# Adding two biases by a product on TensorE instead of a pass on VectorE, in an attention and expert kernel

## The edit

The bias divided by the factor is kept as three bf16 rows of a tile of 128 partitions (partitions 0, 64 and 96: the high part, what the first leaves, what the second leaves). A column one_of has ones in those three partitions and zeros elsewhere. One more product, of one_of broadcast and the tile of rows, is accumulated on PE into the bank of the projection and of the values. DVE then does a single operation from the bank, times the factor, written as int8: a pass of 192 columns per tile and two passes of 2 x 192 columns per quad are no longer there. The rows are made on DVE among the constants.

```diff
+                link(dve.memset(one_of[:, :], 0.0))
+                for p in (0, 64, 96):
+                    link(dve.memset(one_of[p:p + 1, :], 1.0))
+                for full, factor, rows_ in ((pB, pA, p_rows), (vB, vA, v_rows)):
+                    link(dve.reciprocal(pr[:, :], factor[:, :]))
+                    link(dve.tensor_tensor(full[:, :], full[:, :], pr[:, :], ALU.mult))
+                    link(dve.tensor_copy(rows_[:, :], full[:, :]))
+                    for p in (64, 96):
+                        link(dve.tensor_tensor(full[p:128, :], full[p:128, :], rows_[p:128, :], ALU.subtract))
+                        link(dve.tensor_copy(rows_[p:128, :], full[p:128, :]))
+                dve.sem_inc(s["bias_rows"], 1)
...
-            def scale_v(q, h, at, bank=v_ps):
+            def quant_v(q, h, at, bank=v_ps):
                 dve.wait_ge(s["xr_filled"], at + 1)
-                dve.wait_ge(s["v_8"], 2 * q + h)
-                dve.tensor_tensor(vacc[0:MAIN], bank, vA[0:MAIN, :].unsqueeze(1).broadcast_to([MAIN, 2, C]),
-                                  ALU.mult).then_inc(s["xr_drained"], 1)
-
-            def quant_v(q, h, at):
-                dve.wait_ge(s["xr_drained"], at + 1)
                 if q:
                     dve.wait_ge(s["v_cast"], 4 * q + (2 * h - 2))
-                dve.tensor_tensor(v8[0:MAIN, 2 * h:2 * h + 2, :], vacc[0:MAIN],
-                                  vB[0:MAIN, :].unsqueeze(1).broadcast_to([MAIN, 2, C]), ALU.add).then_inc(s["v_8"], 1)
+                dve.tensor_tensor(v8[0:MAIN, 2 * h:2 * h + 2, :], bank, vA[0:MAIN, :].unsqueeze(1).broadcast_to([MAIN, 2, C]),
+                                  ALU.mult).then_inc(s["xr_drained"], 1)
...
                     dve.wait_ge(s["proj_ready"], n - 2)
-                    dve.tensor_tensor(pr[:, :], proj_ps, pA[:, :], ALU.mult).then_inc(s["pr_a"], 1)
+                    if st >= 4:
+                        dve.wait_ge(s["resid"], n - 3)
+                    dve.tensor_tensor(pr8[:, :], proj_ps, pA[:, :], ALU.mult).then_inc(s["pr_a"], 1)
...
-                    scale_v(q + 1, 0, fill(st, "v", 0))
+                    quant_v(q + 1, 0, fill(st, "v", 0))
...
-                if 3 <= st < NT + 3:
-                    dve.wait_ge(s["pr_a"], n - 2)
-                    dve.tensor_tensor(pr8[:, :], pr[:, :], pB[:, :], ALU.add).then_inc(s["pr_b"], 1)
...
                 if nxt and i == 2:
-                    quant_v(q + 1, 0, fill(st, "v", 0))
-                    scale_v(q + 1, 1, fill(st, "v", 1))
+                    quant_v(q + 1, 1, fill(st, "v", 1))
...
-                if nxt and i == 2:
-                    quant_v(q + 1, 1, fill(st, "v", 1))
...
                     for kind, W in enumerate((WA, WA, WD)):
-                        ins = pe.matmul(bank[:, b, :], xT[:, kind, MAIN * i:MAIN * i + MAIN], W[:, 768:768 + C], start=kind == 0, stop=kind == 2)
+                        pe.matmul(bank[:, b, :], xT[:, kind, MAIN * i:MAIN * i + MAIN], W[:, 768:768 + C], start=kind == 0, stop=False)
+                    ins = pe.matmul(bank[:, b, :], one_of[:, :].broadcast_to([128, MAIN]), v_rows, start=False, stop=True)
...
                     for c in range(HC):
-                        ins = pe.matmul(proj_ps, oq[:, 128 * c:128 * c + 128], WpT[:, c, :],
-                                        start=c == 0, stop=c == HC - 1)
+                        pe.matmul(proj_ps, oq[:, 128 * c:128 * c + 128], WpT[:, c, :], start=c == 0, stop=False)
+                    ins = pe.matmul(proj_ps, one_of[:, :].broadcast_to([128, 128]), p_rows[:, :], start=False, stop=True)
```

More of the change, by code:

```diff
@@ L102, in audio_tower @@
         v8 = carve([4, C], I8, 1)
-        vacc = carve([2, C], F32, 4)
+        used[0] += 2 * C
         row_0 = carve([3, ROW], F16, 2)
@@ L171, in audio_tower @@
         pB = sb("pB", [128, C], F32)
+        p_rows = sb("p_rows", [128, C], BF16)
+        v_rows = pB[:, 0:C // 2].bitcast(BF16)
+        one_of = sb("one_of", [128, 1], BF16)
         fs = sb("fs", [128, 2], F32)
@@ L285, in audio_tower @@
             scored score_ready diag_ready bcast tied ranked picked gathered evac_x stat_a stat_b var1 root1
-            norm1 high1 low1 pool_steps xT_tail xr_filled xr_drained qk_cast v_8 v_cast
+            norm1 high1 low1 pool_steps xT_tail xr_filled xr_drained qk_cast bias_rows v_cast
             scores_ready u_ready max_ready w_ready g_ready rho_ready pow_ready sq_ready e_ready
             sum_ready sum1_ready ln_ready y_ready ratio_ready rb_ready p_ready pT_ready pTs_ready o_ready
-            o8_ready oq_ready proj_ready pr_a pr_b resid stats2
+            o8_ready oq_ready proj_ready pr_a resid stats2
             dve_chain root2 var2 ssq2 base_ready norm2 high2 low2 tT_drained ter_copied coeffs
@@ L626, in send_row, with cast_v @@
                                         oob_is_err=False).then_inc(row_sent[q % 3], 16)
-            def cast_v(q, r, h):
-                pool.wait_ge(s["v_8"], 2 * q + (h + 1))
+            def cast_v(q, r, h, at):
+                pool.wait_ge(s["xr_drained"], at + 1)
                 settled()
@@ L666, in slot @@
                     if i == 2:
-                        cast_v(q + 1, rn, 0)
-                        cast_v(q + 1, rn, 1)
+                        cast_v(q + 1, rn, 0, fill(st, "v", 0))
+                        cast_v(q + 1, rn, 1, fill(st, "v", 1))
                 if i == 2 and st // 3 + 2 < NQ:
@@ L1108, in _ @@
             for h in range(2):
-                scale_v(0, h, 9 + h, v_first[h])
-                quant_v(0, h, 9 + h)
-                dve.wait_ge(s["v_8"], h + 1)
+                quant_v(0, h, 9 + h, v_first[h])
+                dve.wait_ge(s["xr_drained"], 10 + h)
                 for b in range(2):
@@ L1283, in slot @@
                 if 3 <= st < NT + 3:
-                    dve.wait_ge(s["pr_b"], n - 2)
+                    dve.wait_ge(s["pr_a"], n - 2)
                     dve.scalar_tensor_tensor(xsel[:, m, :], pr8[:, :], sc[:, 4:5], xsel[:, m, :], ALU.mult,
                                              ALU.add).then_inc(s["resid"], 1)
-                if nxt and i == 2:
-                    quant_v(q + 1, 1, fill(st, "v", 1))
                 if quad_at(st, TURN) is not None:
@@ L1525, in _ @@
             pe.wait_ge(s["xr_drained"], 9)
+            pe.wait_ge(s["bias_rows"], 1)
             project_v(0, 0, 9, v_first[0])
```

## The program it belongs to

```python
h = take the 88 best scored of 125 tokens, in each of 32 batches   # (32, 88, 192)
# quantised attention on layernorm(h)
x @ fq_weight(w_qkv, sw_qkv).T + b_qkv        # then fq_act(., s_a1): clip(round(. / s) + 128, 0, 255)
...                                           # scores, an integer softmax by powers of two, o = attn @ v
o = o @ fq_weight(w_proj, sw_proj).T + b_proj
h = h + fq_act(o, s_a3)
h = h + experts(layernorm(h))                 # 16 experts, the best 4 for each token
```

## Baseline

| what | value |
|---|---|
| time, median of 3 (lowest to highest) | 822.89 us (820.53 to 824.03) |
| profiled execution, own time / span | 821.59 us / 819.8 us |
| DVE busy | 617.3 us (75%) |
| ACT busy | 546.3 us (67%) |
| POOL busy | 435.3 us (53%) |
| PE busy | 424.9 us (52%) |
| granted TensorE clock, mean | 0.693 of full |

### Profiler output for the unedited kernel

How to read it: one execution, slowest core, us unless ns; L and a number is a source line. 1 busy time by engine, 2 the same in 40 slices (tenths; PEclk the granted TensorE clock), 3 DMA queues, 4 the chain that set the end, 5 groups by cost and what they waited for, 6 DMA issues and landing times. The chain is left out here.

```text
span 819.8 us, 16017 instructions
## 1 busy us (share of the span) xinstructions
PE 424.9 (52%) x4141; PEld 279.7 (34%) x4142; DVE 617.3 (75%) x1844; ACT 546.3 (67%) x914; POOL 435.3 (53%) x542
## 2 busy tenths in 40 slices
PE   0377554544546354454533221198788788788400
PEld 0122222232323233232322211176556566565300
DVE  3686578899999979989797854676767657676378
ACT  0224399999998979989797621677677666776300
POOL 9443252828366684848758666425454554545500
PEclk9989655555555555555555555599999999999855
DMA  8579999696102020120000111223233332322095
GB/s 181 47 165 320 318 321 294 191 294 179 29 2 82 33 78 20 42 59 33 24 33 20 42 56 61 86 82 105 85 114 90 89 94 71 107 85 60 1 374 193
DMA packets 102400, 93.47 MB, mean 114 GB/s; under 512 B 14822, under 2 KB 96493, under 8 KB 102338
## 3 DMA queue, kind: packets, MB, share of 16 engines
q1 hardware_dynamic: 88938, 72.87, 32.3%
q0 software_dynamic: 10272, 17.70, 6.3%
q10 hardware_dynamic: 3128, 2.16, 0.9%
HBM read 35.21 MB, written 61.24 MB: 118 GB/s over the span
## 5 line engine op out<-in xcount | busy, mean ns | idle before, releaser
L688 POOL DMA_INDIRECT expert_rows<-stage,dest x118 | 119.3, 1011 | 131.0 <-DVE dest L1422 67.8
L624 POOL DMA_INDIRECT region<-rows,slots x60 | 64.1, 1068 | 22.1 <-issue 14.3
L1387 DVE TENSOR_SCALAR arena<-pP 64x256 f32<-64x256 f32 x59 | 25.2, 426 | 56.9 <-remote 38.1
L539 POOL TENSOR_TENSOR w1s<-stage,w1s 128x384 f16<-128x384 f32 (+8 forms) x72 | 62.4, 866 | 6.8 <-ACT w1s L750 1.7
L1713 PE MATMUL pX<-w2s,stage 128*128 x472 | 57.0, 249 | 10.1 <-issue 5.4
L1494 PE MATMUL pX<-arena,WA 128*128 128x384 f16 x86 | 35.0, 510 | 41.1 <-ACT arena L778 30.3
L1601 PE MATMUL pP<-idb,S_p 128*88 128x128 bf16 x192 | 25.8, 316 | 55.5 <-DVE S_p L1261 55.5
L922 ACT ACTIVATE stage<-arena 128x512 f16<-128x512 f32 x59 | 37.1, 629 | 18.3 <-DVE arena L1418 15.5
L653 POOL CAST oq<-o 128x384 bf16<-128x384 int8 x24 | 17.3, 720 | 59.4 <-ACT o L844 59.4
L1626 PE MATMUL pP<-WpT,oq 128*128 128x192 bf16 x72 | 15.3, 349 | 59.1 <-ACT pTs L869 56.8
L1713 PEld LDWEIGHTS pX<-w2s,stage 128*128 128x128 f16 x472 | 38.9, 98 | 19.6 <-issue 15.6
(11 more groups left out here) (369 smaller groups left out, 1740.8 us busy)
## 6 DMA issues: line engine op xcount, KB each, us to landing
region<-zrow SPq DMA_DIRECT2D x45, 800.0 KB
arena<-region SPq DMA_DIRECT2D x59, 200.0 KB
w1s<-expert_rows SPq DMA_DIRECT2D x16, 384.0 KB, 7.9
stage<-in_L_ffn_w_dram SPq DMA_DIRECT2D x24, 192.0 KB
stage<-in_L_ffn_w_dram SPq DMA_DIRECT2D x8, 384.0 KB
w2s<-expert_rows SPq DMA_DIRECT2D x8, 384.0 KB, 13.5
arena<-in_x_dram SPq DMA_DIRECT2D x4, 672.0 KB
expert_rows<-stage,dest POOLq DMA_INDIRECT x118
```

What stands on the lines that cost most here:

```text
L539: pool.tensor_tensor(ws[rows, min(kind + 1, 3), two, to:to + width], st[rows, :, at:at + width], ws[rows, kind, two, to:to + width], ALU.s ...
L624: pool.indirect_dma_start(region_rows, bass.IndirectOffsetOnAxis(ap=slots[q % 3][:, i, m:m + 1], axis=0), rows[q % 3][:, i, :].bitcast(I16 ...
L688: pool.indirect_dma_start(y_dram, bass.IndirectOffsetOnAxis(ap=dest[(st - 7) % 8][:, j:j + 1], axis=0), ysb[b][:, j, :], None, bounds_chec ...
```

## A guess before measuring

The prediction took DVE to bound most of a slot in the attention stage. From 822.9 us it took 10 us for the loop and its filling and added 7 us for new constants: about 820 us, between 812.0 and 827.5.

## Timing with the edit

Change in run time: +0.66%.

The changed kernel took 828.53 us (median of 10 runs, 826.15 to 829.30), the kernel before, run beside it, 822.08 us (median of 10, 820.53 to 826.03). The ratio is 1.0066, with a 95% interval of 1.0049 to 1.0084: slower by 5.4 us by the ratio, by 6.4 us by the medians. In a later set, on other executions, the same pair stood at 1.0092 (1.0065 to 1.0118). The profiled execution of the changed kernel took 830.31 us, with a span of 828.6 us.

The account below looks back on a forecast made before the run.

Parts of the forecast that it names:

- The constants: First stage, on DVE while PE waits for the ranks: making the bias rows adds its full time, 7 us.
- Their hardest term: Among the constants: a reciprocal of 192 columns takes about 1.4 us by columns, two of them 2.8 us.
- The return of the loop: Attention stage: passes taken from DVE shorten the loop and its filling by about 10 us.
- the filling: Before the attention loop: the first quad's two passes, no longer there, give 1 us.
- the last slots: End of the attention loop: they gain 0.4 us each, 4 us in all together with the slots i == 0.
- The seven slots where values are made (i == 2): Attention loop: a quad gains about 0.8 us there, 5 to 6 us over seven quads.
- The wait for the second half of the values: Slots i == 2: DVE arrives before PE has filled it; two more products end PE some 0.3 us later.
- The slots where the input is turned (i == 0) and the last three: Attention loop: these slots gain 0.4 us each, 4 us in all.
- The seven slots where queries and keys are made (i == 1): Attention loop: DVE already waits 0.76 us, set by PE and ACT; removing a 0.475 us pass gives nothing in six or seven.
- PE's extra products: Projection: they lie in PE's idle time; in the values, two more products end PE some 0.3 us later.
- The way to the other side: PE and ACT set more slots, loop returns only 3 us, constants cost 7 us or more: 827.5 us; slower by over 0.5%: 0.2.

## Afterwards

### Why the prediction was wrong

The prediction said about 820 us, 2.9 us faster, between 812.0 and 827.5 us: 10 us back from the attention stage and its filling, 7 us for the new constants. The kernel took 828.5 us, 6.4 us slower.

**The main cause is the building of the bias rows on VectorE (DVE), among the constants of the first stage, while TensorE (PE) waits for the ranks.** The building takes 7.5 us, 45.5 to 53.0 us of the trace, and nothing runs beside it that the path needs: PE's wait grew from 5.11 to 12.23 us. Put alone into the kernel before, with everything else as it was, it made it slower by 1.09% (0.76 to 1.42%), 8.9 us. Replaced by zeros in the changed kernel, it left a ratio of 1.0031 in place of 1.0066 and 1.0092.

**The constants** were forecast at 7 us, all of it added: right in size (7.5 us) and place. Their hardest term, a reciprocal of 192 columns at 1.4 us from rows of 4 and 24 columns, measured 1.35 us. Beside the two reciprocals the forecast counted ten operations where there are twelve; they took 3.7 us against 3.5 us, because the copies to bf16 took only 0.26 us. In the profiled execution another 1.6 us came on top: PE's work after the wait ran at half clock for some 9.5 us, and the way from there to the first normalisation took 30.4 us in place of 28.8 us. The longer wait doesn't explain that: in a second trace of the same kernel, after 12.3 us of waiting, the way took 28.8 us, and with the rows alone built, after 13.3 us, 27.9 us. The Trainium skill, TensorE: Matmul & The Clock Gate, What's actually happening, says: "the default state is throttled, and activity releases the throttle". The traces agree as far as this: 0.50 granted after the idle stretch, before the change and after it, and 1.00 in it where 48 products that nothing reads filled it.

**The return of the loop is the step that failed.** The prediction took 5 to 6 us from the slots where the values are made, 4 us from the others and 1 us from the filling, 10 us. The filling gave 1.65 us (the first normalisation to the loop, 19.33 to 17.68 us). The loop gave 3.0 us (363.97 to 360.98 us; 3.5 us in the second trace), against the 9 to 10 us of the sum. The stretch from the end of the loop to the experts, where it counted a gain for the last slots, lost 1.6 us (62.86 to 64.44 us). Net 3.0 us instead of 10; 7.8 us of delay and 1.6 us of slower PE less these 3.0 us are the 6.4 us by which the experts begin late.

By kind of slot, each taken from its first reduction of scores to the next slot's, the terms came out so:

- The seven slots where values are made (i == 2), forecast at 5 to 6 us, gave 1.6 us in both traces. The wait for the second half of the values was foreseen, at about 1.0 us a quad, and it came: 1.00 us in the quad of the sum, 9.2 us in nine waits in the loop. But the slot did not gain 0.8 us behind it, 0.55 us at the most: over the loop DVE waited longer also for ACT's square and inverse (10.6 to 12.6 us in total), and for the turned rows (12.4 to 14.3 us). This is the term that was most off.
- The slots where the input is turned (i == 0) and the last three, forecast at 4 us, gave 4.2 us, 2.2 and 2.0. But the last three's share did not stay: with the passes gone and no products on PE the last slot was 1.9 us shorter too, and the stretch behind the loop 1.0 us longer.
- The seven slots where queries and keys are made (i == 1) were said to give nothing; those before the last three became 2.8 us longer (2.3 us in the second trace). DVE waits there for PE, and PE for GpSimd, not for ACT as the prediction had it; GpSimd is still at the expert weights. In four of them (slots 4, 7, 10 and 19) the slot grew by 0.2 to 1.3 us, behind slots that had saved 0.2 to 1.2 us. In slots 13 and 16 it kept its 19.36 us, and the 0.6 us that their two neighbours saved was kept. That such a slot can take back what its neighbours saved is the part that was not counted.

With the rows zero and no products on PE, the passes gone and only small writes added, the kernel gained 0.25% (0.04 to 0.45%), 2 us, and its loop 5.0 us. So 10 us were never there, whatever the products cost.

**PE's extra products** were said to lie in its idle time. That is true for the projection as far as the timeline goes; for the values it is not, as the prediction itself counted 0.3 us a quad. With the passes gone and rows of zeros, the kernel with the products took 4.6 us longer than the one without; put alone into the kernel before, they cost 3.0 us (1.2 to 4.8 us), of which its trace shows 0.5 us in the loop and 0.8 us in small writes among the constants. This was missed by the sum, and only part of it is explained: 0.32 us more in each of nine waits for the values, and, in the first comparison, three slots 0.8 to 0.9 us longer where GpSimd came late. The changed kernel has one of these three, so the 4.6 us overstate its cost. The rest is open.

**The way to the other side** had been named: PE and ACT setting more slots than counted, the loop giving back only 3 us and the constants their full 7 us, 827.5 us, with a chance of 0.2 for slower by over 0.5%. Both numbers came, and the time still lay 1 us beyond. The waits of DVE in the loop before, 12.4 us for PE and 10.6 us for ACT on an engine said to bound it, could have been taken as a sign.

### What to carry to other kernels

Taking work from the busiest engine pays only in the stretch up to the next wait that another engine sets: with several such waits in a period, price the saving by period, not by operation. Here some 19 us of passes brought 3 us of loop. Setup that replaces it stands in full where the others wait for it: here 7.5 us once, 2.7 us of them for two reciprocals of whole rows, against 3 us in 24 tiles. Look where setup is placed before looking at what it saves. No run here built the rows at another place, so whether the change would pay then is not shown.

### What the runs showed of the hardware that was not expected

- A reciprocal on DVE is long by columns: 1.35 us for 192, where a multiplication of the same tile took 0.36 us and a copy to bf16 0.26 us. The Trainium skill, VectorE: DVE Perf Modes, First, the fixed hardware budget, says that it runs as an iterative divide with a repeat count of 8. The trace fits that, 7.0 ns a column (1352 ns over 192) against 1.9 ns for the multiplication, and no run here isolates it.
- In the nine traces without the 48 products PE's first pair of products after the wait ran at half clock (2.00 to 2.04 us), and how long that lasted did not follow the length of the wait. Each pair of f32 products of 125x500 took 1.11 us at full clock and 2.04 us at half. After 5.1 us of waiting some 6 us of work ran at half clock, after 12.2 and 12.3 us (the same kernel twice) some 9.5 and 6 us, after 13.3 us some 4 us. A single trace of the changed kernel would have put 1.6 us on the length of the wait.
- The same small operation of GpSimd (32x384) took 0.99 us where it began 0.14 us before a long operation of VectorE (DVE), and 1.81 us where it began 0.69 us after it; through PE this made the slot 0.8 us longer. Which of the two begins first decided this in all 30 slots of this kind that the ten traces hold, six of them long.
- 56 or 112 more products in PE's program, where it waits anyway, came with a wait of PE near the end of the kernel (2.20 and 1.82 us, or 4.17 us in one piece) without changing the time: a wait that shows in one of two traces is not yet a cost.
